# Gelu, query, key and value products as five one-pass float32r products of high and low parts

**Profiler page.** How to read it: one execution, slowest core, us unless ns; L and a number is a source line. 1 busy time by engine, 2 the same in 40 slices (tenths; PEclk the granted TensorE clock), 3 DMA queues, 4 the chain that set the end, 5 groups by cost and what they waited for, 6 DMA issues and landing times. The chain is left out here.

```text
span 1948.9 us, 40486 instructions
## 1 busy us (share of the span) xinstructions
PE 1787.3 (92%) x11628; PEld 1221.9 (63%) x11628; DVE 1243.2 (64%) x3509; ACT 1012.0 (52%) x2406; POOL 290.8 (15%) x448
## 2 busy tenths in 40 slices
PE   5799999999999999999999987779999999999996
PEld 3566667667667667667667743446666666666664
DVE  3366776666767767777677665337776665665653
ACT  1255455455555555555545553346655566666662
POOL 5210120120210211111112011010110000110010
PEclk9899999999999999999999997789999999999998
DMA  4212221221221231221222223023344333343331
GB/s 163 63 43 54 67 69 50 61 77 42 67 83 34 62 84 35 70 78 44 62 78 58 56 77 91 24 70 94 91 105 105 86 98 98 88 113 97 96 89 28
DMA packets 161301, 143.59 MB, mean 74 GB/s; under 512 B 32284, under 2 KB 136488, under 8 KB 161064
## 3 DMA queue, kind: packets, MB, share of 16 engines
q1 hardware_dynamic: 157448, 136.69, 26.2%
q0 software_dynamic: 2304, 4.79, 1.0%
q10 hardware_dynamic: 1440, 0.75, 0.1%
HBM read 82.79 MB, written 50.16 MB: 68 GB/s over the span
## 5 line engine op out<-in xcount | busy, mean ns | idle before, releaser
L985 ACT ACTIVATE prob<-sps 128x324 f32<-128x324 f32 (+1 forms) x1392 | 562.0, 440 | 370.9 <-PE sps L1408 292.5
L1255 DVE TENSOR_REDUCE mxh<-mps 108x1 f32<-108x324 f32 x1152 | 515.2, 486 | 274.7 <-PE mps L1448 272.8
L1448 PE MATMUL mps<-kpack,qpack 96*108 96x324 bf16 x1728 | 386.3, 293 | 17.0 <-PEq L137 5.2
L1408 PE MATMUL sps<-qpack,kpack 128*128 128x324 bf16 (+1 forms) x1344 | 364.6, 311 | 19.0 <-DMA qpack<-mT 6.8
L1448 PEld LDWEIGHTS mps<-kpack,qpack 96*108 96x108 bf16 x1728 | 213.4, 130 | 137.4 <-issue 37.2
L1429 PE MATMUL aps<-prob,v 128*32 128x324 f32 x2688 | 261.9, 455 | 2.3 <-issue 0.7
L1408 PEld LDWEIGHTS sps<-qpack,kpack 128*128 128x128 bf16 (+1 forms) x1344 | 145.0, 112 | 128.1 <-ACT prob L985 70.7
L1387 PE MATMUL lin<-yT,w 128*128 128x324 f32 x576 | 184.0, 450 | 11.8 <-ACT g L884 9.8
L1255 DVE TENSOR_REDUCE mxs<-mps 108x2 f32<-108x392 f32 x288 | 160.5, 557 | 15.9 <-PE mps L1448 12.8
L797 POOL CAST piece<-rest 128x324 bf16<-128x324 f32 x96 | 43.5, 453 | 754.7 <-DVE rest L1086 744.1
L1387 PEld LDWEIGHTS lin<-yT,w 128*128 128x128 f32 x576 | 102.4, 192 | 58.3 <-issue 27.6
(11 more groups left out here) (158 smaller groups left out, 2401.5 us busy)
## 6 DMA issues: line engine op xcount, KB each, us to landing
qpack<-scr_q SPq DMA_DIRECT2D x96, 243.0 KB, 3.3
kpack<-scr_k SPq DMA_DIRECT2D x96, 121.5 KB, 3.4
scr_q<-piece SPq DMA_DIRECT2D x32, 243.0 KB, 2.8
scr_k<-piece SPq DMA_DIRECT2D x32, 243.0 KB, 3.5
kpack<-scr_k SPq DMA_DIRECT2D x96, 81.0 KB, 3.1
bc<-rec_d SPq DMA_DIRECT2D x112, 60.8 KB, 2.4
scr_q<-piece SPq DMA_DIRECT2D x32, 162.0 KB, 3.0
scr_q<-piece SPq DMA_DIRECT2D x64, 81.0 KB, 2.7
```

The costliest lines, as they stand in the source:

```text
L985: nc.scalar.activation(prob[0:rows, slot, :], sps[0:rows, n % 2, 0:N], ACT.Exp, scale=SCALE).then_inc(att.exped.sem, 1)
L1255: nc.vector.tensor_reduce(dst, src, AX.X, ALU.max, negate=True).then_inc(att.mps.free["dve"].sem, 1)
L1408: mm(sps[0:rows, n % 2, 0:N], kpack[:, 4 * q + hd, k * att.rows:k * att.rows + rows], qpack[:, 4 * q + hd, :], start=True, stop=True).then ...
L1448: done = mm(bank[0:P, s * SC:s * SC + k1 - k0], qpack[0:6 * D, 4 * q + hd, t * P:(t + 1) * P], kpack[0:6 * D, 4 * q + hd, k0:k1], start=Tr ...
```

**Starting point.**

| | before |
|---|---|
| median of 3 runs | 1948.81 us (1942.52 to 1952.37) |
| the profiled execution's span | 1948.9 us |
| TensorE (PE) busy | 1787.3 us, 92% |
| weight loads (PEld) | 1221.9 us, 63% |
| VectorE (DVE) | 1243.2 us, 64% |
| ScalarE (ACT) | 1012.0 us, 52% |
| GpSimd (POOL) | 290.8 us, 15% |

**Task.**

```python
h = h + L0_attn(layernorm(h))                         # roll by softmax, done with a DFT
h = h + gelu(layernorm(h) @ in_weight.T + in_bias) @ out_weight.T      # 192 -> 768 -> 192
xt = concat([layernorm(h), sc_token])                 # 324 + 196 rows
q, k, v = xt @ W_qkv                                  # 12 heads of 16
h = h + (softmax(q @ k.T / 4) @ v)[:324] @ W_proj + b_proj
probs = softmax(h @ w_router.T)                       # 4 experts, each takes 162 of 324 tokens
y = layernorm(h) * gamma1 + beta1                     # expert e sees the first 24, 48, 96, 192 channels
hid = sum_over_experts_of_a_token(mask_e * y @ w1.T + b1)   # 768 gelu + 576 query, key, value
z = [gelu(hid[:768]), attention(hid[768:])] @ w2.T + b2     # masked and gated by expert
h = h + z[..., :192] + z[..., 192:]
```

**Patch.** The weights of the four products, and their inputs, are split into a high part (a copy into float32r) and a low part (the rest). The 192 channels are laid out as a first chunk of 128 and a second of 64. In the second chunk the high part stands in the upper 64 partitions beside the high (or low) part in the lower 64. A tile is then five float32r products in place of two float32 ones. ScalarE writes the high parts of the inputs, VectorE the low ones. In the routed layer the counted y is made in place first, and the bias goes in by the count in a fifth product. GpSimd splits the weights of both layers at the start; the second layer's go to DRAM and are fetched at the turn over the first layer's. The counts are written to DRAM once for each partition group and fetched in one transfer instead of five.

```diff
-        w_in = sb("w_in", [KP, 2, FH])
-        w_qkv = sb("w_qkv", [KP, 2, 3 * C])
-        w_1 = sb("w_1", [KP, 2, FH + 3 * C])
+        w_all = sb("w_all", [KP, 2, 2, FH + 3 * C], fp32r)
-        xT2 = sb("xT2", [KP, 2, N])
-        xS = sb("xS", [KP, 2, NK1])
+        xT2 = sb("xT2", [KP, 3, N], fp32r)
+        xS = sb("xS", [KP, 3, NX], fp32r)
-        yT = sb("yT", [KP, 2, N])
+        yT = sb("yT", [KP, 4, N], fp32r)
...
+            def products(w, x, last):
+                return ((w[:, 0, 0], x[:, 0]), (w[:, 1, 0], x[:, 0]), (w[:, 0, 0], x[:, 1]), (w[:, 0, 1], x[:, 2]), (w[:, 1, 1], x[:, last]))
+            def tokens_split(ring, i, what, t, x, c0, rows, fifth, last):
+                b = ring.bank(pe, i, what) if t % 2 == 0 else ring.at(i, what)
+                for n, (w, x) in enumerate(products(w_all, x, fifth)):
+                    done = mm(tiles2(b)[0:rows, t % 2, :], x[:, t * rows:(t + 1) * rows], w[:, c0:c0 + C], start=n == 0, stop=n == 4)
...
+            def channels_split(ring, i, what, c, x, fifth):
+                b = ring.bank(pe, i, what)
+                for n, (w, x) in enumerate(products(w_all, x, fifth)):
+                    done = mm(b[:, 0:N], w[:, c:c + 128], x[:, 0:N], start=n == 0, stop=n == 4)
+                done.then_inc(ring.full.sem, 1)
...
                 elif name == "t2":
-                    transposes(front, i, what, k, xn2)
+                    wide_transposes(front, i, what, k, xn2)
                 elif name == "hid":
-                    by_channel(front, i, what, k, xT2, w_in, 0, 128)
+                    channels_split(front, i, what, 128 * k, xT2, 2)
...
+            def tops_of(ring, i, what, n, dst, k, j):      # ScalarE: the high part
+                ring.filled(act, i, what)
+                nc.scalar.copy(dst[CHUNK[k], 2 * k, 0:N], ring.at(i, what)[CHUNK[k], 0:N]).then_inc(tops[n].sem, 1)
+            def rest_of(ring, i, what, n, dst, k, j):      # VectorE: the low part, frees the bank
+                ring.filled(dve, i, what)
+                dve.wait_ge(tops[n].sem, tops[n].at(j, k + 1))
+                out = dst[0:HALFWAY, 2, 0:N] if k else dst[:, 1, 0:N]
+                nc.vector.tensor_tensor(out, ring.at(i, what)[CHUNK[k], 0:N], dst[CHUNK[k], 2 * k, 0:N],
+                                        ALU.subtract).then_inc(ring.free["dve"].sem, 1)
...
                 elif name == "scale":                       # VectorE, with two more subtractions; ScalarE copies the high parts
-                    nc.vector.tensor_tensor(yT[:, k, :], yB[:, k, :], cntb[:, k, :], ALU.mult).then_inc(yT_ready.sem, 1)
+                    nc.vector.tensor_tensor(yB[CHUNK[k], k, :], yB[CHUNK[k], k, :], cntb[CHUNK[k], k, :], ALU.mult).then_inc(scaled.sem, 1)
+                    for m in range(2 * k):
+                        out = yT[0:HALFWAY, 2, :] if m else yT[:, 1, :]
+                        dve.wait_ge(y_tops.sem, y_tops.at(j, m + 1))
+                        nc.vector.tensor_tensor(out, yB[CHUNK[m], m, :], yT[CHUNK[m], 2 * m, :], ALU.subtract).then_inc(yT_ready.sem, 1)
...
+            def first_weights():                            # GpSimd, in the first pass
+                pool.wait_ge(raw_in.sem, 48)
+                for src, c0, c1 in ((raw_qkv, FH, FH + 3 * C), (raw_in_w, 0, FH)):
+                    step(copy(w_all[:, 0, :, c0:c1], src))
+                    minus(w_all[:, 1, :, c0:c1], src, w_all[:, 0, :, c0:c1], ALU.subtract).then_inc(w_split.sem, 1)
...
+            def second_weights():                           # GpSimd, before the last fill (prob) that the first scores wait for
+                for part in range(2):
+                    pool.dma_start(raw_1, A["w_1"][:, :, cols]).then_inc(raw_1in.sem, 16)
...
+                    pool.dma_start(w_1d[:, 0, :, cols], hi_1.bitcast(fp32)).then_inc(w_1out.sem, 16)
+                    pool.dma_start(w_1d[:, 1, :, cols], lo_1.bitcast(fp32)).then_inc(w_1out.sem, 16)
+                pool.wait_ge(w_1out.sem, 64)
...
+            def second_begins():                            # at the turn
+                front.filled(sp, B - 2, f"hid{FT - 1}")
+                front.filled(sp, B - 2, "qk2")
+                sp.wait_ge(w_1out.sem, 64)
+                second_weights(FH, FH + 2 * C)
+                second_weights(0, FH)
```

More of the change, by code:

```diff
@@ L29 @@
 GROUPS = 3
+HALFWAY = 64
 NP = 12
+NX = 384
+CHUNK = (slice(0, 128), slice(64, 128))
 NK1P = (KT1 - 1) * TK1 + 32
@@ L274, in build @@
 def build(nc, A):
-    fp32, bf16, i32 = mybir.dt.float32, mybir.dt.bfloat16, mybir.dt.int32
+    fp32, fp32r, bf16 = mybir.dt.float32, mybir.dt.float32r, mybir.dt.bfloat16
     ALU, ACT, AX = mybir.AluOpType, mybir.ActivationFunctionType, mybir.AxisListType
@@ L522, in build @@
         ln1_done = signal("ln1_done")
+        tops = [signal("t2_tops", 2), signal("t3_tops", 2)]
+        scaled = signal("scaled", 2)
+        y_tops = signal("y_tops", 3)
+        cnt_in = signal("cnt_in", 16)
+        raw_in = signal("raw_in", 0)
+        raw_1in = signal("raw_1in", 0)
+        split = signal("split", 0)
+        w_split = signal("w_split", 0)
+        w_1out = signal("w_1out", 0)
+        w_1in = signal("w_1in", 0)
         ln2_done = signal("ln2_done")
@@ L560, in build, with raw @@
         LOADS = [
-            (w_in, A["w_in"]), (b_in, A["b_in"]), (w_qkv, A["w_qkv"]), (w_out, A["w_out"]),
-            (w_r, A["w_r"]), (gamma, A["gamma"]), (beta, A["beta"]), (w_p1, A["w_p1"]), (w_1, A["w_1"]),
+            (b_in, A["b_in"]), (w_out, A["w_out"]),
+            (w_r, A["w_r"]), (gamma, A["gamma"]), (beta, A["beta"]), (w_p1, A["w_p1"]),
             (cum, A["cum"]), (cum8, A["cum8"])]
         HALF = B * E // 2
-        NFIRST, NLOAD = len(FIRST), len(LOADS) + 6
-        w_2s = prob[:, 0:6, 0:C]
-        w_2as = prob[:, 6:9, 0:C]
+        NFIRST, NLOAD = len(FIRST), len(LOADS) + 5
+        spare = prob.ap().rearrange("p s n -> p (s n)")
+        def raw(c0, k, n):
+            return spare[:, c0:c0 + k * n].rearrange("p (k n) -> p k n", k=k)
+        raw_in_w, raw_qkv, raw_sc = raw(0, 2, FH), raw(2 * FH, 2, 3 * C), raw(2 * FH + 6 * C, 2, SC)
+        w_2s = raw(2 * FH + 6 * C + 2 * SC, FT, C)
+        w_2as = raw(2 * FH + 6 * C + 2 * SC + FT * C, GROUPS, C)
+        W1C = (FH + 3 * C) // 2
+        raw_1 = raw(0, 3, W1C)
+        hi_1, lo_1 = (raw((3 + 2 * x) * W1C, 2, W1C).bitcast(fp32r) for x in range(2))
         def tiles2(bank):
@@ L578, in _ @@
                 sp.dma_start(dst.ap(), src).then_inc(loads_first.sem, 16)
[L579 to L582, removed]
+            for dst, src in ((raw_in_w, A["w_in"]), (raw_qkv, A["w_qkv"]), (raw_sc, A["sc"])):
+                sp.dma_start(dst, src).then_inc(raw_in.sem, 16)
+            for dst, src in LOADS:
                 sp.dma_start(dst.ap(), src).then_inc(loads.sem, 16)
@@ L667, in first_step @@
                     shared_keys()
+                elif name == "v" and k == 1 and isinstance(j, int) and j == B - 1:
+                    front.filled(sp, i, "v_1")
+                    second_weights(FH + 2 * C, FH + 3 * C)
                 elif name == "todram":
@@ L959, in first_step @@
                     front.filled(act, i, what)
-                    nc.scalar.activation(yA[0:KC, k, :], front.at(i, what)[0:KC, 0:N], ACT.Identity,
-                                         bias=beta[:, k:k + 1], scale=gamma[:, k:k + 1]).then_inc(front.free["act"].sem, 1)
+                    nc.scalar.activation(yA[CHUNK[k], k, :], front.at(i, what)[CHUNK[k], 0:N], ACT.Identity,
+                                         bias=beta[CHUNK[k], k:k + 1], scale=gamma[CHUNK[k], k:k + 1]).then_inc(front.free["act"].sem, 1)
             def second_step(name, k, c, what, j, i):
-                if c != two.parts[what] - 1:
+                if name not in ("scale",) and c != two.parts[what] - 1:
                     return
@@ L974, in second_step @@
                     values(two, moe, j, i, what, k)
+                elif name == "scale":
+                    act.wait_ge(scaled.sem, scaled.at(j, k + 1))
+                    nc.scalar.copy(yT[CHUNK[k], 2 * k, :], yB[CHUNK[k], k, :]).then_inc(y_tops.sem, 1)
+                    if k == 1:
+                        nc.scalar.copy(yT[HALFWAY:, 3, :], yB[HALFWAY:, 1, :]).then_inc(y_tops.sem, 1)
             def quad(att, i, n):
@@ L1018, in _ @@
         def _(dve):
-            for x in (xT1[KC:KP, :, :], vz[KC:KP, :, :], xT2[KC:KP, :, :], qpack[KC:KP, :, :], cntb[:, :, :],
+            for x in (xT1[KC:KP, :, :], vz[KC:KP, :, :], qpack[KC:KP, :, :], cntb[:, :, :],
                       selall[:, :], gateall[:, :], work[:, :]):
@@ L1332, in shared_keys @@
             def shared_keys():
+                pe.wait_ge(w_split.sem, 2)
+                five = products(w_all, xT2, 2)
+                keys, values = slice(FH + C, FH + 2 * C), slice(FH + 2 * C, FH + 3 * C)
                 for m, p in enumerate(SCK):
-                    for k in range(2):
```

(45 more changed lines are left out.)

115 lines of the change are left out of this document (80 added, 35 removed).

**After the run.** Run time went up by 3.1%.

| | before | after |
|---|---|---|
| median | 1950.59 us (4 runs) | 2009.48 us (2001.71 to 2014.45, 4 runs) |
| ratio | | 1.0308, interval 1.0283 to 1.0333 |
| span of the profiled execution | 1948.9 us | 2011.8 us |
| TensorE busy | 1787.3 us, 92% | 1737.8 us, 86% |
| weight loads | 1221.9 us, 63% | 1245.3 us, 62% |

The kernel became 59 us slower while TensorE's busy time fell by 49.5 us. They stand at the first inverse product (`idft`) of the second and of the sixteenth batch and at the first product with `w_2a` of the first and of the last batch. The columns are: busy us (and instructions) of PE, PEld, DVE, ACT and POOL, then the granted clock, the DMA share and GB/s.

A forecast was written before the change was run, and what follows sets the result against it. TensorE, 92% busy, was taken to bound the kernel. Tiles save 124 us; 25 us for hand-offs, 20 us at the start and 5 us at the turn are given back: net 74 us, 1875 us, range 1835 to 1920 us.

The forecast's parts named there:

- The saving of the tiles: Both layers' product tiles: 112 us from 288 gelu-type tiles and 12 us from 96 value tiles, 124 us in all.
- the hand-offs: Tiles wait for ScalarE's copy, then VectorE's subtraction; with VectorE's added passes and nearer maxima, 25 us given back.
- the start: Before the first query parts: GpSimd's weight splitting, some 45 us against 18 us to spare, comes about 20 us late.
- the turn: Between the two layers: the turn waits for its weights, 5 us.
- TensorE sets the pace: Where the change acts: TensorE, busy 92% against VectorE's 64% and ScalarE's 52%, bounds the kernel.
- All that is taken off TensorE's work comes off the time: Both layers: the 124 us saved come off a path that TensorE sets, before what is given back.
- VectorE's maxima: VectorE's maxima (0.52 ms) come nearer to setting the pace as TensorE quickens; counted within the 25 us given back.
- the estimate of 45 us of added GpSimd time: At the start: GpSimd splitting both layers' weights, with transfers out and in between, takes some 45 us.
- The other side: Product tiles: each product costs its weight load, 0.192 us; kernel ends near 1992 us; slower overall given 0.07.

**Why the prediction was wrong.**

The main cause of the slowdown is what was put around the products, not the products. With the five products alone, without low parts of inputs, without the copies and subtractions of the counted y, without the second layer's split and its fetch, the kernel took 1894.0 us; with all of it, 2009.5 us. That is 115 us for the surroundings, against a gain of 53 us over the 1946.6 us of the kernel before. Leaving parts out divides the 115 us:

| left out | kernel | worth |
|---|---|---|
| second layer's split at the start | 2009.5 to 1980.5 us | 29 us |
| then the fetch at the turn | to 1971.5 us | 9 us |
| low parts of the first loop's inputs (by itself) | 2009.5 to 1966.3 us | 43 us |
| the rest, by difference: copies, subtractions and count row of the counted y | | 34 us |

The last row is a difference, so whatever the parts do to each other is in it. With ScalarE's wait for VectorE alone left out of the second loop, the kernel took 1993.2 us, 16 us less; part of that row is this wait.

The forecast was 1875 us, 134 us too low. The saving of the tiles was set 31 us too high (124 for 93 us), 40 us of it did not come off the time (93 for 53 us), the hand-offs were set 52 us too low (25 for 77 us), the start 9 us (20 for 29 us) and the turn 4 us (5 for 9 us), 136 us in all; the kernel before also ran 2 us faster beside these runs.

Point by point:

- *TensorE sets the pace, by its 92% busy share.* Of the kernel before it was nearly true: TensorE idled 3.2 us in a batch of 71.3 us in the first loop and 1.0 us in one of 41.4 us in the second. That it would go on so was the step that failed first. A busy share says nothing of whether the next product's input will be there once the products are shorter. TensorE's gelu, query and key tiles follow chains through ScalarE and VectorE in a fixed order of items. After the change its idle time was 5.4 us a batch in the first loop and 3.7 us in the second. The Trainium skill warns of the busy share, in Perfetto Trace Analysis, Identifying the Most-Contended Engine: the time that matmuls fill is not a good measure of how close TensorE is to its limit, and the arithmetic done and the share of weight loads are to be read instead. The trace agrees that it misleads: weight loads stood at 63% where matmuls stood at 92%, and the matmuls' share fell to 86% while the kernel became slower.
- *A gelu, query or key tile becomes 0.39 us cheaper, a value tile 0.12 us, 124 us in all.* The mechanism was right, the size too large. Two gelu tiles took 2.18 us before and 1.57 us after, 0.31 us a tile, since the first of a tile's products after other work is followed only after 0.25 us and not after 0.14; a value tile gained nothing with weights 128 wide and 0.07 us with 108. That makes 288 x 0.31 + 48 x 0.07 = 93 us. Putting two float32 products back into the changed kernel cost 75 us, and the products alone were worth 53 us.
- *All that is taken off TensorE's work comes off the time.* In the first loop, with the products alone, it seems so: a batch took 68.2 instead of 71.3 us, for nine tiles of 0.31 us. Part of that is luck: TensorE's idle time grew from 3.2 to 3.8 us a batch, and the clock made up for it, as the five half-clock stretches of the kernel before fell away (granted share 0.99 before, 1.00 with the products alone). The second loop did not give it back: 41.4 to 40.3 us, where 9 x 0.31 + 3 x 0.07 = 3.0 us were there to be had. Its idle time grew by 1.5 us a batch (1.0 to 2.5), of which 1 us are waits for ScalarE's gelu and for the transfers of query and key parts. The rest is open.
- *The hand-offs give back 25 us.* They gave back 77 us (43 and 34): no other term missed by more. In the first loop ScalarE's high part, then VectorE's low part stood between transposition and product; VectorE's maxima, the other thing this term was taken for, held TensorE for about 0.6 us a batch there. In the second, ScalarE's copies of the counted y and its wait for VectorE put the next exponentials 2.1 us later in a batch, TensorE idled 1.50 us, and its granted clock fell to half in eleven stretches. Two query tiles took 1.30 and 1.68 us there, where one takes 0.86 us at full clock.
- *The clock* was left out of the sum. In the second loop the granted share fell from 0.99 to 0.96, in the turn from 0.87 to 0.81; without ScalarE's wait it was 0.98, with the products alone 0.99 in the second loop. In the first loop it rose from 0.99 to 1.00. The Trainium skill, in TensorE: Matmul & The Clock Gate, HAM oscillation, describes a loop whose wait puts the clock back to half in each pass; the trace agrees in the main, with thirteen waits of 1.50 us and eleven stretches of half clock in the second loop ahead of its last batch.
- *The start costs 20 us.* It cost 30 us; without the second layer's split the start lost only 5 us, and the whole kernel took 29 us less. The place (GpSimd's weight split ahead of the last fill) and the estimate of 45 us of added GpSimd time were right; the fill ended 39 us later. But the slack was read at the wrong item. The query parts had 18 us to spare, the layer norm's root, which stands ahead of them in GpSimd's list, had 10 (GpSimd had waited 10.3 us for its input), and VectorE waited 24.6 us for it.
- *The turn waits 5 us for its weights.* The weights were hardly waited for. A transfer of 15 KB, issued after them, was: it held TensorE for 13.3 us. Without the fetch the turn was 14.4 us shorter, and the whole kernel 9 us, with intervals that overlap. In DMA: Bandwidth & Descriptors, Queues, rings and completion order, the Trainium skill has each engine take descriptors in the order of its ring, which would let a small transfer wait for large ones ahead of it; the trace agrees, with VectorE released by it at 1204.1 us, 12.4 us after the first of the weight transfers was issued. Whether the small transfer waited its turn or only shared the DMA engines with the large ones, no run separates.
- *The other side, each product as dear as its weight load of 0.192 us.* It did not come about for 324 columns: the load's mean stayed at 0.192 us and five products took 0.80 us, because loads overlap products. The kernel came out slower all the same, past the 1992 us of that case, by another way.

Not tried by themselves: SyncE's new wait for the values (a gap of 6.0 us once, at the turn), the fetch of the count row, once issued late behind the five stores of the counts (TensorE waited 3.2 us for it in the second loop), the first layer's split, and VectorE's passes apart from their waits.

**What to carry to other kernels.**

When engines walk fixed lists, a cheaper product is worth what its inputs' chain lets through: for each step put in front of it, write down which engine makes it, what stands behind that step in the same engine's list, and who waits for that. In the second loop of this kernel the products alone gained 1.1 us a batch (41.4 to 40.3 us), and what was put around them cost 2.8 us (43.1 us). A large fetch is to be issued where no small transfer of the critical chain comes right after it, and one-time work goes where nothing stands behind it in its engine's list.

**What the runs showed of the hardware that was not expected.**

A float32r weight load of 128 columns is no shorter than a float32 one: both have a mean of 0.192 us in the gelu products. Inside a tile that does not show with 324 columns: the median distance between the starts of two products is 0.149 us, shorter than the load, so loads overlap products, and close to the 0.14 us of bf16. With 192 columns it is 0.113 us for weights 128 wide and 0.096 us for 108, while float32 products of 192 columns stand 0.162 us apart with either; so for float32r the width of the weights, and not the columns alone, seems to set the pace there. Only the first product of a tile after other work takes longer: the second starts after 0.25 us with 324 columns and after 0.198 us with 192. For a value tile that makes 0.198 + 4 x 0.113 = 0.65 us, as much as the four float32 products at 0.162 us, and is why it gained nothing. A gelu tile comes to 0.80 us in a pair and to 0.86 us alone between scores, against 0.75 us for five such distances. Why the first distance is longer, no run shows.

An engine that was busy nine tenths of the time still fell to 1.2 GHz again and again: beside a wait of 0.3 to 0.7 us and one of 1.5 us in a batch, eleven times in the second loop of the kernel after, three times with ScalarE's wait taken out (its longest wait for the exponentials was then 0.9 us), and never ahead of the last batch in the kernel before or with the products alone. Quicker products could also give clock back: in the first loop five half-clock stretches fell away with them, and with two float32 products back in the tiles there were seven again.
